# Query projection: two products on a 512-column operand, with the halves added afterwards

### What does this kernel compute?

```python
h = layernorm(x)                        # 256 x 1024 per core
q = h @ Wq.T                            # 16 heads of 96
k, v = concat(ctx, h) @ Wk.T, ... @ Wv.T    # 4 key heads, 512 keys
x = x + tanh(g0) * softmax(q k^T / sqrt(96)) v @ Wo.T
x = x + tanh(g1) * layernorm(fc2(expert(fc1(h2)) * r) + down(relu(up(h2))**2))
```

### What was edited?

The query units take the path of the up units: `w_hi` is multiplied with `x_hi` and `x_lo` as one operand of 512 columns, `w_lo` with `x_hi` as 256 columns. The two halves of the bank are then added: ScalarE copies the second half to SBUF, VectorE adds it to the first in PSUM, and the copies to `q_hi` wait for that sum. ScalarE's weight splits of a query step move behind the copy of the second half.

```diff
+        q_second = xn[:, 0, 0:SEQ]
 # ScalarE
-                for u in SPLITS.get(s, ()) if kind != "up" else ():
+                for u in SPLITS.get(s, ()) if kind not in ("q", "up") else ():
                     split_w(u)
                 elif kind == "q":
                     g, t = s[1:]
                     b = when_full(act, s)
+                    copy(q_second[:, :], bank[b][:, SEQ:2 * SEQ]).then_inc(q_second_done, 1)
+                    for u in SPLITS.get(s, ()):
+                        split_w(u)
+                    act.wait_ge(q_sum_done, g * HT + t + 1)
                     copy(q_hi[g % 2][0:HD, t, :], bank[b][0:HD, 0:SEQ])
                     copy(q_hi[g % 2][32 * t:32 * t + 32, 3, :], bank[b][HD:P, 0:SEQ]).then_inc(q_hi_done, 1)
 # VectorE
                     b = when_full(dve, s)
+                    dve.wait_ge(q_second_done, g * HT + t + 1)
+                    v_.tensor_tensor(bank[b][:, 0:SEQ], bank[b][:, 0:SEQ], q_second[:, :],
+                                     ALU.add).then_inc(q_sum_done, 1)
                     dve.wait_ge(q_hi_done, g * HT + t + 1)
 # TensorE, kinds "q" and "up"
-                        if kind == "up":
-                            op = column_product(bank[b][:, :], wh[:, c], wl[:, c], x_parts[:, :, kc, :],
-                                                kc == 0, kc == KC - 1)
-                        else:
-                            op = split_product(bank[b][:, 0:SEQ], wh[:, c], wl[:, c], x_hi[:, kc, :], x_lo[:, kc, :],
-                                               kc == 0, kc == KC - 1)
+                        op = column_product(bank[b][:, :], wh[:, c], wl[:, c], x_parts[:, :, kc, :],
+                                            kc == 0, kc == KC - 1)
```

More of the change, by code:

```diff
@@ L384, in layer_kernel @@
         xn_ready, x1_hi, x2_hi = sem("xn_ready"), sem("x1_hi"), sem("x2_hi")
-        kv_hi, q_hi_done = sem("kv_hi"), sem("q_hi_done")
+        kv_hi, q_second_done, q_sum_done, q_hi_done = (
+            sem(n) for n in ("kv_hi", "q_second_done", "q_sum_done", "q_hi_done"))
         p_used, p_ready, p_exp, p_hi_done, weighed = (
```

### What did one profiled run look like?

The page is one execution under the profiler, slowest core; times in us unless marked ns, Lnnn a source line. Parts: engine busy times, 40 slices in busy tenths (PEclk is TensorE's granted clock), DMA queues, the critical chain, the costliest instruction groups (busy, mean ns, idle before and its releaser), DMA issues.

```text
span 300.0 us, 4233 instructions; the slowest of 8 cores (299.0 to 300.0 us)
## 1 busy us (share of the span) xinstructions
PE 287.4 (96%) x1571; PEld 248.2 (83%) x1571; DVE 155.5 (52%) x279; ACT 169.7 (57%) x278; POOL 205.8 (69%) x107
## 2 busy tenths in 40 slices
PE   5997999999999999999999999999999999999990
PEld 5997999988988988777888878898888888888780
DVE  3454541674584986876464633597666500000375
ACT  3557963557768779988651571546556554444200
POOL 0365353669788799983979323397899899998600
PEclk9999999999999999999999999999999999999997
DMA  6995261442240250343255296054666666786003
GB/s 165 278 286 187 72 159 52 142 141 69 72 140 0 73 139 11 132 147 136 76 190 148 75 251 171 10 167 174 168 186 199 181 191 226 216 242 186 34 17 125
DMA packets 13493, 42.26 MB, mean 141 GB/s; under 512 B 1824, under 2 KB 3104, under 8 KB 13472
## 3 DMA queue, kind: packets, MB, share of 16 engines
q1 hardware_dynamic: 13184, 41.98, 46.5%
q10 hardware_dynamic: 288, 0.00, 0.0%
HBM read 40.93 MB, written 1.05 MB: 140 GB/s over the span
## 4 chain that ended last, share of the span: by engine, by line
PE 81%; DMA 6%; POOL 5%; ACT 3%; DVE 3%; issue 1%; SPq 1%; DVEq 0%
PE bank L1042 16%; PE bank L1043 16%; PE bank L1044 16%; PE bank L1048 10%; DMA w_st<-in_w_kv 6%; PE bank L1049 5%; PE bank L1081 2%; PE bank L1240 2%; PE bank L1254 2%; PE bank L1241 2%; PE bank L1242 2%; PE bank L1255 2%; PE bank L1256 2%; POOL p_lo L711 2%; POOL w_lo L711 2%; ACT xn L568 1%
## 5 line engine op out<-in xcount | busy, mean ns | idle before, releaser
L711 POOL TENSOR_TENSOR w_lo<-w_st,w_hi 128x1024 fp32r<-128x1024 f32 x57 | 138.1, 2438 | 51.9 <-ACT w_hi L528 51.9
L528 ACT ACTIVATE w_hi<-w_st 128x1024 fp32r<-128x1024 f32 x57 | 59.6, 1052 | 22.8 <-PE bank L1044 14.3
L1048 PE MATMUL bank<-x_parts,w_hi 128*128 128x512 f32 x128 | 45.8, 402 | 0.0
L1049 PE MATMUL bank<-x_parts,w_lo 128*128 128x256 f32 x128 | 35.9, 281 | 0.0
L711 POOL TENSOR_TENSOR p_lo<-t,p_hi 128x512 fp32r<-128x512 f32 x24 | 30.7, 1291 | 4.3 <-ACT p_hi L652 4.2
L1048 PEld LDWEIGHTS bank<-x_parts,w_hi 128*128 128x128 f32 x128 | 24.1, 188 | 6.1 <-POOL w_lo L711 0.3
L1042 PE MATMUL bank<-x_parts,w_hi 128*128 128x256 f32 x96 | 27.3, 285 | 0.0
L1043 PE MATMUL bank<-x_parts,w_hi 128*128 128x256 f32 x96 | 27.1, 282 | 0.0
L1044 PE MATMUL bank<-x_parts,w_lo 128*128 128x256 f32 x96 | 27.1, 282 | 0.0
L886 DVE TENSOR_REDUCE row_max<-bank 128x1 f32<-128x512 f32 x32 | 21.6, 689 | 8.6 <-PE bank L1081 8.1
L1049 PEld LDWEIGHTS bank<-x_parts,w_lo 128*128 128x128 f32 x128 | 24.2, 189 | 0.0
(11 more groups left out here) (187 smaller groups left out, 714.8 us busy)
## 6 DMA issues: line engine op xcount, KB each, us to landing
w_st<-in_w_down SPq DMA_DIRECT2D x20, 512.0 KB, 4.7
w_st<-in_w_up SPq DMA_DIRECT2D x16, 512.0 KB, 4.6
w_st<-in_w_q SPq DMA_DIRECT2D x12, 512.0 KB, 4.0
w_st<-in_w_o SPq DMA_DIRECT2D x12, 512.0 KB, 4.0
w_st<-in_w_kv SPq DMA_DIRECT2D x7, 384.0 KB, 7.4
w_st<-in_w_fc SPq DMA_DIRECT2D x4, 512.0 KB, 4.4
c_st<-in_ctxT SPq DMA_DIRECT2D x4, 256.0 KB, 8.2
rows<-in_x SPq DMA_DIRECT2D x2, 512.0 KB, 8.0
```

The lines of the kernel that those rows point to most:

```text
L528: copy = lambda o, i_: nc.scalar.activation(o, i_, ACT.Copy)
L711: return nc.gpsimd.tensor_tensor(out_, x32, hi.bitcast(F32), ALU.subtract)
L1048: mm(bank_.rearrange("p (a s) -> p a s", a=2), w, parts, start=first, stop=False)
L1049: return mm(bank_[:, 0:SEQ], wl, parts[:, 0, :], start=False, stop=final)
```

### How long did it take before?

| what | value |
|---|---|
| time, median of 3 runs | 303.05 us (301.35 to 303.27) |
| profiled execution, its own time | 301.92 us, span 300.0 us |
| busy share PE, VectorE, ScalarE, GpSimd | 96%, 52%, 57%, 69% |
| PE busy, 60 to 120 us | 5 us of every 5 |
| ScalarE weight copy `w_hi`, 128x1024 | 57 times, mean 1,052 ns |
| ScalarE copy to `q_hi` | 24 times, median 381 ns |
| VectorE subtraction to `q_lo` | 24 times, median 424 ns |
| VectorE product of the maxima (L891) | 4 times, median 1,218 ns |

### Did it help?

The edit cost 5.1% of the run time.

The changed kernel takes 317.75 us (median of 4 runs, 317.33 to 318.01) against 302.3 us before in the same comparison: a ratio of 1.051, with a 95% interval of 1.049 to 1.054. It is 15.5 us slower, almost three times the 5.6 us that were forecast.

The account below looks back on a forecast made before the run. TensorE was taken to bound the query units' stretch. Nothing gained, and waits of 1.4 + 1.2 + 3 us, 5.6 us "minus little", went with a forecast of 308.3 us, range 304.3 to 311.5 us.

Parts of the forecast that it names:

- TensorE bounds the stretch, and what it must newly wait for lengthens the kernel: Query units' stretch, 50 to 120 us: TensorE has no idle time worth naming, so its new waits add to the time.
- The product form gains 0 us: Over 96 query-unit chunks: one weight load fewer saves nothing, a chunk taking 0.35 us in either form; sum 0 us.
- The first product with the third head waits 1.4 us: Third head's first product: copy, weight copy and q_hi behind each other make q_hi about 1.4 us later, and TensorE waits.
- The first score comes another 1.2 us later: First score: it waits for the masked maxima, which VectorE reaches behind unit (1, 0)'s longer chain, about another 1.2 us.
- Later groups repeat the first wait at 0.7 us three times: Later groups, after the third unit: the first wait recurs, estimated at 0.7 us three times, within another 3 us.
- About 0.4 us at each other boundary: Other boundaries in later groups: about 0.4 us lost at each through late exponentials and late GpSimd weight splits, within another 3 us.
- Late weight splits: Other boundaries in later groups: weight splits on GpSimd come late, sharing with late exponentials the about 0.4 us at each.

### Why was the prediction wrong?

The direction was right, the size was not: 308.3 us was forecast (304.3 to 311.5 us), 317.75 us was measured, against 302.3 us before.

The main cause, as measured: the copy of the second half and the addition put a relay of ScalarE and VectorE behind each query unit, and TensorE waits for it. Without the copy and the addition (a kernel that leaves `w_hi x_lo` out of the queries), and with the weight copies where they were before, the kernel took 301.12 us. Nearly half of the loss is the place of the addition in VectorE's list at two of the boundaries between slots: it stood behind three products of 2.1 us together that weigh an earlier slot's output, ScalarE waited for the sum with ready exponentials behind it, and TensorE stopped for 1.95 and 3.48 us and then ran at a halved clock for a while. With only these three products moved later in VectorE's list, the kernel took 310.33 us instead of 317.75 us: 7.4 us of the 15.5 us. The rest is the relay behind each unit, which still cost 9.2 us against the kernel of 301.12 us.

Step by step:

- *TensorE bounds the stretch, and what it must newly wait for lengthens the kernel.* Held. Ten stops sum to 12.1 us on the slowest core, and 3.4 us of clock were not granted there; 15.5 us is the difference of the times. That this fits to the tenth is chance: the small gain of the next point goes off, and slow restarts come on (about 1 us, an estimate: at full clock the second product after a stop starts 0.30 to 0.34 us after the first where 0.235 us is usual, ten times).
- *The product form gains 0 us.* Nearly held: with the product alone the kernel took 301.12 us against 302.42 us. Chunks of 0.36 us became 0.345 us (the mean) in the first units; the forecast read one chunk of each form, both at 0.35 us. The Trainium skill, "TensorE: Matmul & The Clock Gate", section "Back-to-back issue gap", gives an isolated matmul of N columns N / 2.4 ns and 2.5 ns more. One matmul less in 96 chunks would then be worth 0.24 us, an estimate by that page; the trace shows the same direction with more (0.015 us a chunk, 1.4 us). The starts of 256-column products stand 0.12 us apart in the trace, where that formula has 0.109 us; the measurement decides.
- *The first product with the third head waits 1.4 us, since copy, weight copy and the copy to `q_hi` stand behind each other.* The size held, 1.35 us, but not for that reason alone. With the weight copies put back ahead of the unit the stop was 1.36 us all the same: VectorE's addition came behind a reduction of the row maxima (0.69 us), and in the changed kernel the addition ended 0.06 us after the weight copy. The forecast had one of two ways of the same length and took VectorE as free on the other; that the size held is in part luck.
- *The first score comes another 1.2 us later, behind the longer chain of unit (1, 0).* Held: 1.33 us. The VectorE product of the maxima, which follows that chain, ends at 68.78 us, and the score starts 0.22 us later; before the change these were 64.73 us and 0.21 us. Two early stops beside it, 0.29 and 0.71 us, were not in the forecast: VectorE, held by the chain of the second unit, handed back banks and read the row maxima late.
- *Later groups repeat the first wait at 0.7 us three times.* Held as an estimate: 0.67, 0.83 and 0.82 us. Here the weight copy had its share, as with it put back ahead of the unit 0.41, 0.41 and 0.46 us were left.
- *About 0.4 us at each other boundary, through late exponentials and late weight splits.* This step failed. The two boundaries cost 1.95 and 3.48 us, another stop 0.65 us, and the clock 3.4 us: 9.5 us where about 1 us stood. The mechanism was named (late exponentials) but priced with VectorE free. VectorE's other work at these boundaries was left out: three weighing products of 0.7 us each stand ahead of the second unit's addition there, and at the longer stop the product of the maxima, 1.2 us, stands ahead of the first unit's.
- *The clock was not in the sum at all.* This step failed with it: a stop was counted at its own length, and 3.4 us came on top on the slowest core.
- *Late weight splits.* A minor term: with ScalarE's weight copies put back ahead of the wait the kernel took 315.81 us, 1.9 us less, and both long stops stayed as they were. With the weight copies put back and the weighing products moved it took 310.13 us, no real gain over 310.33 us with the products moved alone.

### What carries over to other kernels?

A sum that moved here from TensorE's accumulation to a relay of two other engines cost the place of each new step in those engines' lists more than the length of the steps: the copy and the addition are 0.4 us each, and at the first long stop the addition began 2.8 us after the copy did, since 2.1 us of unrelated work stood ahead of the addition. Before adding a handover, read from the trace what the receiving engine does at that moment at every place where the step recurs, and what stands behind the wait on the engine that gets the answer back. On a kernel whose TensorE is hardly ever idle, price a new stop a second time with the lower clock: here 1.7 us was not granted on the slowest core after a stop of 1.95 us and as much after one of 3.48 us, four of the eight cores lost nothing after the first of these, and none lost anything after a stop of 1.38 us.

### What did the hardware show?

The same stop had two outcomes. In the profiled execution of the changed kernel all cores had the first long stop (1.95 to 1.99 us), with the same busy time, but the clock fell on cores 0, 1, 4 and 7 and stayed at 1.00 on cores 2, 3, 5 and 6. Cores 0 and 3, stretch from 90 to 100 us, in that order (granted clock third from the end):

```profile
90.00:100.00 10.00, 8.05 (x33) 6.29 (x32) 3.82 (x7) 6.22 (x12) 5.98 (x5) 0.83 0.19 68
...
90.00:100.00 10.00, 8.01 (x38) 6.29 (x38) 4.64 (x9) 7.11 (x14) 6.35 (x5) 1.00 0.31 101
```

The view of all cores has their spans:

```profile
core 0: 315.2 us, clock 0.977
...
core 3: 312.6 us, clock 0.992
```

After the stop of 3.48 us every core ran below full clock for a while (0.66 to 0.85 as the mean from 120 to 130 us). After the stop of about 1.4 us in the kernel with the weighing products moved, all eight cores stayed at 1.00. With the weight copies put back as well, the stop was 1.90 to 1.95 us on all cores, and the clock fell on cores 0, 2 and 6 (0.66 or 0.67 from 115 to 120 us) and stayed at 1.00 on the other five. So the length of the stop does not settle it: core 3 of the changed kernel kept its clock after 1.99 us, and core 0 of the kernel with both orders changed lost it after 1.90 us. What does settle it, the runs don't show. That the engine runs at two levels is what the Trainium skill, "TensorE: Matmul & The Clock Gate", section "What's actually happening", describes: the throttled state is the default, and activity releases it. The trace agrees as far as it goes, with 0.50 in the stretches fully after a long stop, 1.00 in those away from them, and values between only in stretches next to these.
